# Other steps for the pieces of three token groups that run beside the frame steps and the expert blocks

### What does this kernel compute?

```python
def reference(x, ...):
    # tok: three layers  x = BN(A @ (x @ W)), relu after the first two
    x = layer(x, A, W0, ..., relu=True); x = layer(x, A, W1, ..., relu=True)
    h = layer(x, A, W2, ..., relu=False).mean(axis=2)          # (32, 64, 64)
    # attn: layernorm, mixer (convolution, silu, running sum, gate), layernorm, MLP with gelu
    h = h + attn(layernorm(h), ...)
    # ffn: rmsnorm, rotary causal attention (4 heads, 2 of keys), rmsnorm, top-2 of 8 experts
    h = h + ffn(layernorm(h), ...)
    return h
```

### Which lines change?

Only the numbers in the tables change, for the second, third and last group; the first group's table is only wrapped anew. Each engine keeps the order of its instructions within a group; what moves is the step or block beside which each piece stands, and so its place among the frame work, the expert work and the pieces of the other groups. No instruction is added or removed.

```diff
...
 SECOND_GROUP = dict(
-    last_layer=49, h_tokens=50, rsqrt_0=50, h_residual=51, x_rsqrt_0=51, normalise_0=52, x_norm_0=52, turn_0=53,
-    scale_0=54, mixer_in=57, copy_xc=58, silu_z=58, convolve=58, silu_xc=59, skip=59, turn_xc=60, copy_tok=61,
-    running_sums=61, gate_y=62, mixer_out=66, add_mixer=67, square_1=68, rsqrt_1=68, add_x=69, normalise_1=70,
-    turn_1=71, scale_1=72, fc1_a=73, gelu_a=74, fc1_b=75, gelu_b=76, fc2=77, add_mlp=78, square_2=79,
-    rsqrt_2=79, x_rsqrt_2=80, normalise_2=81, x_norm_2=81, turn_2=82, scale_2=83, qk_0=83, rotate_0=84, qk_1=85,
-    rotate_1=86, fold=88, keys_a=89, keys_b=89, make_values=90, copy_values=91, scores_0=91, mask_0=94,
-    scores_1=97, shift_0=95, mask_1=98, exp_0=98, probs_0=99, shift_1=99, copy_p0=100, exp_1=100, probs_1=101,
-    copy_p1=102, values=105, divide=106, turn_y=107, copy_y=109, project=109, add_attention=110, rsqrt_3=110,
-    residual=111, scale_twice=115, turn_tokens=116, tokens_high=117, tokens_low=117, router=118, logits=119,
-    router_exp=120, first=120, second=124, gates=125)
+    last_layer=49, h_tokens=49, rsqrt_0=48, h_residual=49, x_rsqrt_0=49, normalise_0=51, x_norm_0=56, turn_0=53,
+    scale_0=53, mixer_in=57, copy_xc=57, silu_z=58, convolve=57, silu_xc=60, skip=61, turn_xc=61, copy_tok=61,
+    running_sums=62, gate_y=62, mixer_out=65, add_mixer=68, square_1=69, rsqrt_1=69, add_x=70, normalise_1=70,
+    turn_1=71, scale_1=72, fc1_a=74, gelu_a=75, fc1_b=77, gelu_b=77, fc2=78, add_mlp=78, square_2=78, rsqrt_2=79,
+    x_rsqrt_2=86, normalise_2=81, x_norm_2=89, turn_2=84, scale_2=85, qk_0=85, rotate_0=85, qk_1=87, rotate_1=87,
+    fold=89, keys_a=90, keys_b=91, make_values=93, copy_values=93, scores_0=95, mask_0=95, scores_1=97, shift_0=97,
+    mask_1=97, exp_0=98, probs_0=100, shift_1=100, copy_p0=102, exp_1=102, probs_1=103, copy_p1=104, values=105,
+    divide=107, turn_y=108, copy_y=109, project=111, add_attention=111, rsqrt_3=111, residual=112, scale_twice=112,
+    turn_tokens=115, tokens_high=115, tokens_low=116, router=116, logits=116, router_exp=121, first=118, second=119,
+    gates=125)
 
 
 THIRD_GROUP = dict(
-    last_layer=90, h_tokens=91, rsqrt_0=91, h_residual=92, x_rsqrt_0=92, normalise_0=93, x_norm_0=93, turn_0=94,
-    scale_0=95, mixer_in=95, copy_xc=96, silu_z=96, convolve=96, silu_xc=97, skip=97, turn_xc=98, copy_tok=99,
-    running_sums=99, gate_y=100, mixer_out=101, add_mixer=102, square_1=103, rsqrt_1=103, add_x=104,
-    normalise_1=105, turn_1=106, scale_1=107, fc1_a=107, gelu_a=108, fc1_b=109, gelu_b=110, fc2=111,
-    add_mlp=113, square_2=114, rsqrt_2=114, x_rsqrt_2=115, normalise_2=116, x_norm_2=116, turn_2=117,
-    scale_2=118, qk_0=118, rotate_0=119, qk_1=120, rotate_1=121, fold=122, keys_a=123, keys_b=123,
-    make_values=124, copy_values=125, scores_0=125, mask_0=126, scores_1=127, shift_0=127, mask_1=128,
-    exp_0=128, probs_0=129, shift_1=129, copy_p0=130, exp_1=130)
+    last_layer=91, h_tokens=91, rsqrt_0=90, h_residual=92, x_rsqrt_0=92, normalise_0=92, x_norm_0=94, turn_0=93,
+    scale_0=95, mixer_in=95, copy_xc=95, silu_z=96, convolve=95, silu_xc=97, skip=99, turn_xc=99, copy_tok=100,
+    running_sums=100, gate_y=100, mixer_out=101, add_mixer=101, square_1=102, rsqrt_1=102, add_x=108,
+    normalise_1=105, turn_1=106, scale_1=106, fc1_a=107, gelu_a=108, fc1_b=110, gelu_b=111, fc2=112, add_mlp=112,
+    square_2=113, rsqrt_2=112, x_rsqrt_2=119, normalise_2=114, x_norm_2=120, turn_2=115, scale_2=116, qk_0=116,
+    rotate_0=116, qk_1=120, rotate_1=120, fold=121, keys_a=122, keys_b=123, make_values=124, copy_values=124,
+    scores_0=125, mask_0=125, scores_1=126, shift_0=126, mask_1=126, exp_0=128, probs_0=128, shift_1=128,
+    copy_p0=129, exp_1=128)
 
 
 THIRD_TAIL = dict(
-    probs_1=0, copy_p1=1, values=2, divide=2, turn_y=4, copy_y=4, project=6, add_attention=7, rsqrt_3=7, residual=9,
-    scale_twice=12, turn_tokens=14, tokens_high=14, tokens_low=15, router=17, logits=17, first=24, second=28,
-    router_exp=45, gates=48)
+    probs_1=0, copy_p1=2, values=1, divide=0, turn_y=2, copy_y=3, project=7, add_attention=6, rsqrt_3=2, residual=5,
+    scale_twice=9, turn_tokens=13, tokens_high=14, tokens_low=14, router=18, logits=16, first=21, second=26,
+    router_exp=45, gates=51)
 
 
 LAST = dict(
-    last_layer=1, h_tokens=1, rsqrt_0=1, h_residual=2, x_rsqrt_0=2, normalise_0=4, x_norm_0=4, turn_0=6, scale_0=6,
-    mixer_in=7, copy_xc=7, convolve=7, silu_z=8, silu_xc=9, skip=9, turn_xc=10, copy_tok=10, running_sums=11, gate_y=11,
-    mixer_out=13, add_mixer=13, square_1=13, rsqrt_1=13, add_x=14, normalise_1=17, turn_1=19, scale_1=19, fc1_a=20,
-    fc1_b=21, gelu_a=21, gelu_b=21, fc2=25, add_mlp=24, square_2=24, rsqrt_2=24, x_rsqrt_2=25, normalise_2=28,
-    x_norm_2=28, turn_2=31, scale_2=31, qk_0=32, qk_1=32, rotate_0=32, rotate_1=33, fold=35, keys_a=35, keys_b=35,
-    make_values=36, copy_values=36, scores_0=38, scores_1=39, mask_0=39, mask_1=40, shift_0=41, shift_1=42, exp_0=45,
-    exp_1=45, probs_0=48, probs_1=48, copy_p0=48, copy_p1=48, values=50, divide=50, turn_y=52, copy_y=52, project=53,
-    add_attention=53, rsqrt_3=53, residual=54, scale_twice=56, turn_tokens=58, tokens_high=58, tokens_low=59,
-    router=61, logits=61, first=67, router_exp=67, second=69, gates=71)
+    last_layer=1, h_tokens=1, rsqrt_0=1, h_residual=1, x_rsqrt_0=1, normalise_0=4, x_norm_0=1, turn_0=6, scale_0=4,
+    mixer_in=7, copy_xc=6, convolve=6, silu_z=7, silu_xc=9, skip=11, turn_xc=10, copy_tok=11, running_sums=11,
+    gate_y=10, mixer_out=13, add_mixer=12, square_1=13, rsqrt_1=12, add_x=19, normalise_1=15, turn_1=19, scale_1=19,
+    fc1_a=20, fc1_b=21, gelu_a=21, gelu_b=21, fc2=23, add_mlp=24, square_2=24, rsqrt_2=24, x_rsqrt_2=28,
+    normalise_2=29, x_norm_2=29, turn_2=31, scale_2=31, qk_0=32, qk_1=32, rotate_0=29, rotate_1=31, fold=34,
+    keys_a=33, keys_b=36, make_values=35, copy_values=36, scores_0=39, scores_1=42, mask_0=39, mask_1=42,
+    shift_0=42, shift_1=43, exp_0=45, exp_1=45, probs_0=48, probs_1=48, copy_p0=46, copy_p1=48, values=50,
+    divide=48, turn_y=51, copy_y=51, project=53, add_attention=53, rsqrt_3=46, residual=55, scale_twice=56,
+    turn_tokens=58, tokens_high=58, tokens_low=58, router=62, logits=61, first=61, router_exp=65, second=69,
+    gates=72)
```

More of the change, by code:

```diff
@@ L107 @@
     running_sums=17, gate_y=18, mixer_out=19, add_mixer=20, square_1=21, rsqrt_1=21, add_x=22, normalise_1=23,
[L108 to L111, removed]
@@ L112 @@
-    copy_p1=49, values=50, divide=51, turn_y=52, copy_y=53, project=53, add_attention=54, rsqrt_3=54,
-    residual=55, scale_twice=57, turn_tokens=58, tokens_high=59, tokens_low=59, router=60, logits=61,
-    router_exp=62, first=61, second=63, gates=65)
-SECOND_GROUP = dict(
-    last_layer=49, h_tokens=50, rsqrt_0=50, h_residual=51, x_rsqrt_0=51, normalise_0=52, x_norm_0=52, turn_0=53,
-    scale_0=54, mixer_in=57, copy_xc=58, silu_z=58, convolve=58, silu_xc=59, skip=59, turn_xc=60, copy_tok=61,
-    running_sums=61, gate_y=62, mixer_out=66, add_mixer=67, square_1=68, rsqrt_1=68, add_x=69, normalise_1=70,
-    turn_1=71, scale_1=72, fc1_a=73, gelu_a=74, fc1_b=75, gelu_b=76, fc2=77, add_mlp=78, square_2=79,
-    rsqrt_2=79, x_rsqrt_2=80, normalise_2=81, x_norm_2=81, turn_2=82, scale_2=83, qk_0=83, rotate_0=84, qk_1=85,
-    rotate_1=86, fold=88, keys_a=89, keys_b=89, make_values=90, copy_values=91, scores_0=91, mask_0=94,
-    scores_1=97, shift_0=95, mask_1=98, exp_0=98, probs_0=99, shift_1=99, copy_p0=100, exp_1=100, probs_1=101,
-    copy_p1=102, values=105, divide=106, turn_y=107, copy_y=109, project=109, add_attention=110, rsqrt_3=110,
-    residual=111, scale_twice=115, turn_tokens=116, tokens_high=117, tokens_low=117, router=118, logits=119,
-    router_exp=120, first=120, second=124, gates=125)
@@ L130 @@
-THIRD_GROUP = dict(
-    last_layer=90, h_tokens=91, rsqrt_0=91, h_residual=92, x_rsqrt_0=92, normalise_0=93, x_norm_0=93, turn_0=94,
-    scale_0=95, mixer_in=95, copy_xc=96, silu_z=96, convolve=96, silu_xc=97, skip=97, turn_xc=98, copy_tok=99,
-    running_sums=99, gate_y=100, mixer_out=101, add_mixer=102, square_1=103, rsqrt_1=103, add_x=104,
-    normalise_1=105, turn_1=106, scale_1=107, fc1_a=107, gelu_a=108, fc1_b=109, gelu_b=110, fc2=111,
-    add_mlp=113, square_2=114, rsqrt_2=114, x_rsqrt_2=115, normalise_2=116, x_norm_2=116, turn_2=117,
-    scale_2=118, qk_0=118, rotate_0=119, qk_1=120, rotate_1=121, fold=122, keys_a=123, keys_b=123,
-    make_values=124, copy_values=125, scores_0=125, mask_0=126, scores_1=127, shift_0=127, mask_1=128,
-    exp_0=128, probs_0=129, shift_1=129, copy_p0=130, exp_1=130)
+    turn_1=24, scale_1=25, fc1_a=25, gelu_a=26, fc1_b=27, gelu_b=28, fc2=29, add_mlp=30, square_2=31, rsqrt_2=31,
@@ new lines @@
+    x_rsqrt_2=32, normalise_2=33, x_norm_2=33, turn_2=34, scale_2=35, qk_0=35, rotate_0=36, qk_1=37, rotate_1=38,
```

(4 more changed lines are left out.)

### What did one profiled run look like?

One profiled execution on the slowest core, in us unless ns is written; L12 is line 12 of the kernel. 1 busy time (PEld: TensorE's weight loads), 2 busy tenths in 40 slices (PEclk: granted clock), 3 DMA queues, 4 the chain that ended last, 5 costly groups with the idle time before them and its releaser, 6 DMA issues.

```text
span 842.4 us, 17522 instructions
## 1 busy us (share of the span) xinstructions
PE 827.7 (98%) x6732; PEld 784.2 (93%) x6732; DVE 654.2 (78%) x1123; ACT 565.8 (67%) x941; POOL 477.6 (57%) x723
## 2 busy tenths in 40 slices
PE   8999999999999999999999999999999999999997
PEld 8999999999999999999999999889999998899897
DVE  6777777877889778788889778688876978876566
ACT  2676776786786866776786676667766677645643
POOL 2556565567857566457655748556566754464233
PEclk9999999999999999999999999999999999999999
DMA  5101100100100101001010010010100100000000
GB/s 190 60 2 23 23 6 17 23 10 16 24 4 21 21 4 25 12 12 25 1 24 18 7 23 13 13 19 5 24 12 14 23 1 14 2 4 4 8 4 10
DMA packets 25285, 16.00 MB, mean 19 GB/s; under 512 B 22387, under 2 KB 24037, under 8 KB 24960
## 3 DMA queue, kind: packets, MB, share of 16 engines
q1 hardware_dynamic: 24974, 14.90, 7.4%
q10 hardware_dynamic: 242, 0.16, 0.1%
HBM read 11.68 MB, written 3.38 MB: 18 GB/s over the span
## 4 chain that ended last, share of the span: by engine, by line
PE 87%; DVE 7%; ACT 3%; issue 1%; DMA 1%; SPq 0%; DVEq 0%
PE ps L506 40%; PE ps L492 9%; PE ps L515 8%; PE ps L516 7%; PE ps L517 7%; PE ps L884 4%; PE ps L869 2%; PE ps L870 1%; PE ps L481 1%; DVE buf_r L1377 1%; PE ps L661 1%; PE ps L700 1%; PE ps L640 1%; PE ps L648 1%; DVE buf L1692 1%
## 5 line engine op out<-in xcount | busy, mean ns | idle before, releaser
L1151 POOL TENSOR_TENSOR buf<-buf,mean_a 128x300 f32<-128x300 f32 x510 | 382.5, 778 | 278.7 <-ACT buf L933 274.0
L506 PE MATMUL ps<-gcn_sb,buf 113*128 113x150 f32 x2736 | 388.9, 294 | 1.2 <-DVE buf_r L1377 1.0
L506 PEld LDWEIGHTS ps<-gcn_sb,buf 113*128 113x128 f32 x2736 | 358.9, 189 | 2.1 <-DVE buf_r L1377 1.6
L923 ACT ACTIVATE buf_r<-ps 128x450 fp32r<-128x450 f32 x342 | 185.5, 547 | 107.3 <-PE ps L506 107.3
L1377 DVE TENSOR_TENSOR buf_r<-ps,buf_r 128x450 fp32r<-128x450 f32 x342 | 209.2, 623 | 56.0 <-ACT buf_r L923 54.8
L933 ACT ACTIVATE buf<-ps,c,bn_t 128x900 f32<-128x900 f32 x171 | 188.3, 1101 | 87.7 <-PE ps L517 86.6
L1402 DVE TENSOR_REDUCE buf<-buf 128x12 f32<-128x900 f32 (+1 forms) x171 | 184.6, 1079 | 1.1 <-POOL buf L1151 0.9
L1382 DVE TENSOR_SCALAR buf<-ps 113x512 f32<-113x512 f32 x171 | 117.8, 689 | 84.4 <-PE ps L492 82.9
L515 PE MATMUL ps<-buf_r,w1g_h 128*128 128x450 f32 x342 | 144.0, 421 | 0.3 <-ACT buf L933 0.2
L517 PE MATMUL ps<-buf_r,w1g_l 128*128 128x450 f32 x342 | 125.7, 367 | 0.0
L516 PE MATMUL ps<-buf_r,w1g_h 128*128 128x450 f32 x342 | 125.6, 367 | 0.0
(11 more groups left out here) (181 smaller groups left out, 636.9 us busy)
## 6 DMA issues: line engine op xcount, KB each, us to landing
buf_g<-gx_rows SPq DMA_DIRECT2D x43, 63.3 KB
gx_rows<-gx_parts SPq DMA_DIRECT2D x21, 126.6 KB, 3.7
moe_sb<-moe SPq DMA_DIRECT2D x1, 2064.0 KB, 13.2
x_tile<-x SPq DMA_DIRECT2D x21, 84.4 KB, 3.6
buf_g<-gx_rows SPq DMA_DIRECT2D x42, 42.2 KB
tail_sb<-tail SPq DMA_DIRECT2D x1, 1397.5 KB, 8.5
buf_g<-gx_rows SPq DMA_DIRECT2D x43, 21.1 KB
gcn_sb<-gcn SPq DMA_DIRECT2D x1, 574.0 KB, 4.1
```

The source lines that it names most:

```text
L506: mm = pe.matmul(g_ps[:, v, at:at + 2 * V], h1[:, par, b, :], g("mix", BR)[:, b % 2 * 2 * V:(b % 2 + 1) * 2 * V], start=(k == 0), stop=(k ...
L923: act.activation(gh[:, par, v * HALF:(v + 1) * HALF], g_ps[:, v, :], ACT.Copy).then_inc(g_high, 1)
L1151: a = pool.tensor_tensor(split(h2w[:, par, :], SF)[:, cols, :], split(h2[:, par, :], SF)[:, cols, :], mean_a[:].rearrange("p (a v) -> p a ...
```

### What were the times without the change?

| | |
|---|---|
| time, median of 3 (lowest to highest) | 844.36 us (843.96 to 844.51) |
| profiled execution: its own time | 844.2 us |
| profiled execution: span | 842.4 us |
| mean granted TensorE clock | 0.998 of full speed |
| TensorE (PE) busy | 827.7 us (98%) |
| VectorE (DVE) busy | 654.2 us (78%) |
| ScalarE (ACT) busy | 565.8 us (67%) |
| GpSimd (POOL) busy | 477.6 us (57%) |
| the chain that ended last, by engine | PE 87%; DVE 7%; ACT 3%; issue 1%; DMA 1% |

### What was expected?

TensorE was taken to bound the kernel almost everywhere, busy 827.7 of 842.4 us. From 844.4 us, 2.5 us of credited wins were subtracted and 0.4 us of VectorE cost added: 842.3 us, range 838.8 to 846.5.

### Did it help?

The edit hardly moved the run time (+0.47%).

The changed kernel takes 848.07 us (median of 6, 847.51 to 849.74) against 844.31 us before: ratio 1.0047, 95% interval 1.0036 to 1.0058. It is slower. The profiled execution has a span of 845.6 us, 3.2 us more than before; it is the fastest of the six, with a mean granted clock of 1.000, while the three at 0.996 to 0.998 took 848.40 to 849.74 us.

The account below looks back on a forecast made before the run.

Parts of the forecast that it names:

- the second group's key fold: Step 88, moved to 89: its 0.9 us wait for ScalarE's copy of the frame products goes; credited 0.9 us.
- the end of the frame steps: Between 700 and 740 us, where TensorE lacks 2.1 us to third and last group pieces; credited 1.0 us.
- The 0.6 us credited for the expert blocks: Between 780 and 820 us, where TensorE lacks 1.1 us; 0.6 us of it credited as won.
- the up products' 1.3 us: TensorE's wait at the up products, counted within the 2.1 and 1.1 us lacking at 700–740 and 780–820.
- the cost on VectorE: Two VectorE pieces share a step more often (95, 78, 112); most taken as absorbed, 0.4 us charged.
- the tolerance from ScalarE: Four key copies take 2.42 us in one step, the matmul behind waited 0.2 us; suggests VectorE doubling is mostly absorbed.
- The rival that it named, late low halves: Doubled VectorE steps delay low halves, some ten steps by 0.5 us each: about 846.9 us; chance of slower 0.21.
- three doubled steps that the prediction listed: At 95 second group's mask and third's convolution; at 78 and 112 two sums; within the 0.4 us charged.
- The 0.8 us per step that the prediction used: VectorE, 78% busy, was taken to have about 0.8 us free of each 3.80 us frame step.

### Why was the prediction wrong?

The prediction was 842.3 us, faster; measured were 848.07 us against 844.31, slower by 3.8 us.

**What it got right: where the change wins.** It credited 0.9 us for the second group's key fold (matmuls that add up the two halves of the rotated keys), which no longer stands at a step where ScalarE's copy of the raw frames' products is still under way; that wait of 0.9 us left the list of TensorE's waits. It credited 1.0 us for the end of the frame steps, and TensorE's busy time between 700 and 740 us rose by 1.2 us. The up products (the experts' first matmuls) waited 0.3 us instead of 1.3. The 0.6 us credited for the expert blocks between 780 and 820 us did not come (busy time fell by 0.2 us). The prediction counted the up products' 1.3 us into these two stretches, but they stood at 731, 733 and 772 us, none of it in this one; here TensorE waited 0.75 and 0.18 us for the gated sums (VectorE's weighting of the experts' outputs), and it did so after, too. In the expert blocks as a whole that wait grew from 0.9 to 2.3 us.

**Where it failed: the cost on VectorE.** It charged 0.4 us, with two steps of reasoning that did not hold. It took the tolerance from ScalarE, where 2.42 us of key copies in one step cost TensorE 0.2 us, and applied it to VectorE. And it looked only for steps with two VectorE pieces, and never at the distance between a piece and what it reads. Measured was a rise of TensorE's waits for the low halves from 1.0 to 5.0 us, with 0.9 us more at the router. (The low halves are what VectorE subtracts from TensorE's mix over the vertices; until that is done, the next mix has to wait.) The rival that it named, late low halves, was the right one, and its 846.9 us were nearer; but it came from some ten steps of 0.5 us, where there were five of 0.6 to 1.1 us. Of the three doubled steps that the prediction listed, the mask and convolution at 95 cost TensorE nothing, the MLP sum and squares at 78 cost 1.00 us, and the pair at 112 (the token scaling and the third group's MLP sum, which it called two sums) 1.10 us.

**The main cause, with what shows it.** VectorE was kept from the frame for too long at a time, in five places of 2.8 to 5.1 us, and TensorE waited 0.6 to 1.1 us behind each, 4.7 us in all. VectorE works through its program in order, and the frame's low halves stand behind the token pieces. Three of the places begin with a wait. The change put pieces at the step of the piece that they read, or one step behind a reciprocal root of GpSimd: VectorE waited 2.1 us at a normalisation, 1.7 us at the MLP sum, 1.5 us at the token scaling, where it had waited at most 0.3 us. It then did the piece, in some steps two of them, and came late to the frame. In the other two places (1.06 and 0.61 us of TensorE's waits) VectorE waited 0.3 us at most; there it was work, lengthened beside GpSimd's weighting, that kept it. With the pieces that waited, and some that hang on them, moved one or two steps off, the kernel took 844.09 us, the time of the kernel before (ratio 0.9998, 0.9988 to 1.0008), and the waits for the low halves fell from 5.0 to 1.7 us; these moves also took work out of two of the five places. With three such short distances put into the kernel before, and no step doubled, it took 846.19 us instead of 844.45.

**Distance or work?** Both, added up. With the waits left in and only the second piece taken out of the doubled steps (and the router one step later), the kernel took 844.57 us, though VectorE still waited as long. What counts is how long VectorE is away from the frame, less what TensorE has of other work of its own in that step (token pieces, and every fourth step the raw frames' products). From the timelines, each held time being the start of VectorE's next regular frame instruction less the end of the last one:

| place | VectorE held | TensorE's other work | difference | TensorE waits |
|---|---|---|---|---|
| changed kernel: second group's normalisation, behind a wait | 3.01 us | 0.21 us | 2.80 us | 0.90 us |
| changed kernel: MLP sum and squares, behind a wait | 4.57 us | 1.78 us | 2.79 us | 1.00 us |
| changed kernel: token scaling and third group's MLP sum, behind a wait | 5.12 us | 2.33 us | 2.79 us | 1.10 us |
| changed kernel: third group's normalisation before its attention and the split of the raw frames' products, no wait | 3.33 us | 0.66 us | 2.67 us | 1.06 us |
| changed kernel: third group's mixer sum, wait 0.29 us | 2.77 us | 0.44 us | 2.33 us | 0.61 us |
| three short distances in the kernel before: normalisation | 2.99 us | 0 | 2.99 us | 1.10 us |
| pieces that waited moved off: MLP sum and squares, no wait | 2.72 us | 0.49 us | 2.23 us | 0.26 us |
| pieces that waited moved off: third group's MLP sum and squares, no wait | 2.72 us | 0 | 2.72 us | 0.75 us |
| doubled steps taken apart: MLP sum alone, wait kept | 3.76 us | 1.78 us | 1.98 us | 0.21 us |
| three short distances in the kernel before: token scaling | 3.25 us | 1.78 us | 1.47 us | 0 |

The difference less TensorE's wait is 1.6 to 2.0 us wherever TensorE waits; 1.47 us cost nothing. The two places of the changed kernel with little wait follow close on another long one, so that VectorE comes to them late already. The number is read off these places; no run was made to test it beyond them. The 0.8 us per step that the prediction used is VectorE's spare time in the long run. Each engine works some steps ahead of the next, so VectorE can be away for longer once; how that depends on the depth of the buffers was not varied.

**Why the same number is not the same time.** The tables give one number to a step, but the engines are not at the same place when they reach it. GpSimd does its pieces of a step behind that step's weighting, which takes 2.2 us and follows layer 1; VectorE does its pieces of the step two of its own steps earlier. This is why a normalisation two steps behind its root found it ready in the kernel before and, one step behind it, waited 2.1 us.

**The rest.** The last mix came 3.05 us later, of 3.2 us in the span, so the loss is in the frame steps. The expert blocks' tables alone, with the frame tables of before, cost 1.8 us (846.29 us); in the executions with a mean granted clock of 0.999 or more it was 1.0 to 1.4 us. In the changed kernel almost nothing is lost there; that this is because the third group arrives earlier was not tested. Moving the token scaling behind the first gating took away 1.4 us of wait there and put 2.0 us before the token transposes (844.06 us, no gain). In the last group one pair of VectorE pieces (the first shift and the second mask) also changes its order, against what was said of the change; what that is worth was not run. How much a better order of the expert blocks is worth was not settled.

### What carries over to other kernels?

Before moving a piece in a schedule of in-order engines, list for each moved piece how far behind its producer it lands on the other engine, in time and not in step numbers; a moved consumer holds up everything that stands behind it on its engine. Add the wait and the work behind it, at the length that the work has beside its neighbours, take off what the bottleneck engine has to do itself meanwhile, and compare with how long the bottleneck can go on without that engine (here 1.6 to 2.0 us), not with the engine's average spare time. Tolerance seen on one engine says nothing of another, whose results are needed at another point.

### What did the runs show of the hardware?

VectorE's instructions with two sources in SBUF took about twice as long when GpSimd was at its weighting. The normalisation (L1445) and the token scaling (L1554), their durations in ns as least, median and most, after (before, the medians were 423 and 683):

```profile
L1445 DVE TENSOR_TENSOR n_tok<-d_tok,row_t x12: 411/510/1023, 221.5 to 777.4; 128x256 f32<-128x256 f32 x12
```

```profile
L1554 DVE TENSOR_TENSOR n_twice<-x_new,row_t x4: 683/1202/1233, 415.2 to 813.1; 128x512 f32<-128x512 f32 x4
```

A piece that starts when GpSimd's root is done starts together with GpSimd's next weighting, so the wait can lengthen the piece as well: the second group's normalisation took 0.97 us where the shortest takes 0.41 (it took 0.92 us before, too, beside the end of a weighting and the sum of GpSimd behind it), the token scaling 1.23 us where the shortest takes 0.68. The weighting beside it grows from 2.23 to 2.41 us. The page "SBUF — State Buffer" of the Trainium skill, section "SBUF: two separate sides", states that VectorE and GpSimd share one pair of ports, which a VectorE instruction with two SBUF inputs or a GpSimd instruction that reads SBUF holds for its whole length while the other is blocked; the doubled durations agree with it. Two kinds of VectorE instruction with one source were longer beside the weighting as well: a small product (L1450) took up to 0.67 us where the shortest takes 0.17, a cast (L1310) 0.73 us instead of 0.27.

A single idle time of 2.2 us of TensorE, at the router, was followed by a granted clock of 0.59 of full speed over 5 us (0.73 over the 5 us in which it ended), most of it at the lower of the two levels, 1.2 GHz. The 0.9 to 1.1 us waits at the mix were followed by no such fall in the profiled execution of the changed kernel. Other idle times did not all end alike. With the pieces that waited moved off, TensorE waited 1.35 us for the gated sums, and the granted clock was 0.60 and 0.54 in the next two stretches of 2 us, again mostly at 1.2 GHz; the changed kernel waited 1.38 us there and kept 1.00, and with the token scaling moved back as well TensorE waited 2.00 us at the token transposes and kept 1.00. The time of an execution goes with its clock: with the pieces that waited moved off, the six with a mean granted clock of 0.999 or more took 843.75 to 844.12 us, the four at 0.997 and 0.998 took 844.61 to 845.02 us.
